# A transformed convolution in a transformer layer: where the taps' loads stand, and which products of a step come first

## The chip, the cores and the metric

The kernel runs on the eight cores of one Trainium2 chip; each core works on its own rows, without exchange. A core has TensorE (matrix products), VectorE, ScalarE and GpSimd (element-wise work), and SyncE (SP), which issues transfers to sixteen DMA engines. Each engine works through its own instructions in order and meets the others at semaphores. The metric is the time of the slowest core in microseconds.

## What is computed

A layer of two halves, each a residual around a normalised branch. The change touches only the first operation of the first half, a convolution of three taps along the sequence, from 4096 to 3072 channels:

```
x = layernorm(inputs)
x = conv_general_dilated(x, conv_w, window_strides=(1,), padding='SAME')   # conv_w: (3, 4096, 3072)
q, k, v = split(x, 3)
...            # heads, causal attention in blocks of 128, output and projection
x = inputs + layernorm(...)
...            # feed-forward: 4096 -> 11008 -> 4096 with a gate and low-rank parts
x = x + layernorm(...)
```

## The kernel before

**Input transform** (`pe_input_transform`, `v_input`, `s_input`). The rows come in nine windows of 116, as two DMAs of 1 MB each (L1569) into one of two buffers `xw`. VectorE takes the statistics of the next window (L763) and ScalarE normalises to bf16 (`xb`, L1235). TensorE multiplies each window by a small band matrix (L340), which gives five combinations of every five neighbouring rows; ScalarE copies 22 of the 32 channel chunks into `vt`, VectorE ten, in five copies (L756). From five combinations per three output rows, five products per three outputs replace the nine of a direct convolution.

**Convolution** (`pe_conv`, L374). The output channels are worked off in 24 *columns* of 128, each in four *steps* (`CJ` = 4) of 1024 input channels: 96 steps, counted by n. A step has five products of eight matrix instructions each, 128 x 128 by 342 columns, each product into its own PSUM bank. Two of them use a tap as it is, straight out of the loaded buffer `raw` (these are the taps' own products); three use sums of taps with factors, which are made in the kernel and lie in `gsum`. `raw` and `gsum` have three buffers each, so step n uses buffers n mod 3.

**The sums.** For every step ScalarE writes three multiples of taps (L1250 to L1253, into `gsum` and a buffer `gone`), and VectorE makes the three sums from them in five operations (`v_sums`, L782 to L790). For the first two steps GpSimd writes the multiples (L1683 to L1687), since ScalarE and VectorE are busy with the input. Both wait until the step three back, which read the same `gsum` buffer, has ended (`conv`).

**The refills.** SP loads the taps of step n (768 KB, `y_raw`, L1498) into `raw`. The first three loads stand in its queue behind the last input rows; later ones wait until the step three back has ended.

**The closing arithmetic.** When a column is through, ScalarE copies two of its banks (L1259 to L1262) and VectorE combines five banks into the output (`v_conv_out`, L798 to L810). In the queues of both it stands behind the multiples or sums of the *second* step of the next column. TensorE needs ScalarE's copies before the fourth product of the next column's first step, which writes into a bank that they read.

**Order.** All of it is written out by hand, engine by engine: VectorE's order in `v_input` and `v_conv`, SP's in `sync_prog`, TensorE's in `pe_conv`. In `v_input` the sums of the first two steps stand between the last statistics and the last five copies into `vt`. TensorE begins the convolution when all copies are made.

Of the kernel before, what the change touches and what calls it, by code (L numbers as in the profile page):

```python
# [12 lines left out]
ALU = mybir.AluOpType  # L13
# [20 lines left out]
NTR = NW * WP  # L34
# [8 lines left out]
CJ = 4  # L43
RAW_SLOTS = 3
HW_SLOTS = 4
SUM_SLOTS = 3
N_CONV = CC3 * CJ
# [64 lines left out]
def build_nc():  # L112
# [47 lines left out]
    vt = carve("vt", O_V, [128, 5 * DC * NTR], BF16).rearrange("p (i c t) -> p i c t", i=5, c=DC)  # L160
# [10 lines left out]
    ta, tb, tc = [carve(f"t{c}", O_T + i * 1376, [128, NTR], F32) for i, c in enumerate("abc")]  # L171
# [72 lines left out]
    def x_zero(t):  # L244
# [5 lines left out]
    B = [es.enter_context(nc.psum_tensor(f"bank{i}", [128, 512], F32)).ap() for i in range(8)]  # L250
    BT = [b.bitcast(BF16) for b in B]

    names = ("gp a_bn a_ag a_va a_sd a_ri a_nm a_ap a_mm a_ea a_ed gx gs_u gs_p gs conv cv_m cv_t cv_a cv_b cv_y "
             "cg cge vg vge pbu pbc sc mx ex rc pn pt ptc av avc wog woe "
             "pjg ev f_bn f_ag f_va f_sd f_ri f_nm f_add g_bn g_ag g_va g_sd g_ri g_nm g_ap g_av gt gtc "
             "sx sy xa xc xs xac m5 m2 c1 c2 s1 s2 r5 r2 ma mb k1 k2 fa fb f1 f2 si hid xd xdc xq xqc dn dqa dqb ds d5 d2 dwa dva dwb dvb dg dnt dtc "
# [89 lines left out]
    def cv_bank(cc, i):  # L346
        return B[(5 * cc + i) % 8]
# [7 lines left out]
    def pe_conv(pe):  # L355
        pe.wait_ge(S["a_ea"], NW * len(A_ACT_K))
        pe.wait_ge(S["a_ed"], NW * len(A_DVE_K))
        for cc in range(CC3):
            for j in range(CJ):
                n = cc * CJ + j  # L360
                w4 = raw[n % RAW_SLOTS].rearrange("p (g d m) -> p g d m", g=3, d=8)
                u4 = gsum[n % SUM_SLOTS].rearrange("p (g d m) -> p g d m", g=3, d=8)
                pe.wait_ge(RS[n % RAW_SLOTS], 16 * (n // RAW_SLOTS + 1))

                if j == 0 and cc >= 2:
                    pe.wait_ge(S["cv_y"], 3 * (cc - 1))
                pe.wait_ge(S["gs"], 2 * (n + 1))
                for i, (v, src) in enumerate(((1, u4[:, 0]), (2, u4[:, 2]), (3, u4[:, 1]), (0, w4[:, 1]), (4, w4[:, 0]))):

                    if i == 3 and j == 0 and cc >= 1:  # L370
                        pe.wait_ge(S["cv_t"], 3 * cc)
                    for d in range(8):
                        dc = j * 8 + d
                        m = pe.matmul(cv_bank(cc, i)[:, 0:NTR], src[:, d, :], vt[:, v, dc, :],  # L374
                                      start=(dc == 0), stop=(dc == DC - 1))
                    if i == 1 and j == CJ - 1:
                        m.then_inc(S["cv_m"], 1)
                m.then_inc(S["conv"], 1)

    def pe_heads(pe):  # L380
# [386 lines left out]
    def v_input(ve):  # L767
        v_window_stats(ve, 0)
        for w in range(NW):
            if w + 1 < NW:  # L770
                v_window_stats(ve, w + 1)
            else:
                v_sums(ve, 0)
                v_sums(ve, 1)
            v_transform_out(ve, w)

    def v_sums(ve, n):
# [15 lines left out]
    def v_conv_out(ve, cc):  # L793
        _, _, m3, m0, mi = [cv_bank(cc, i)[:, 0:NTR] for i in range(5)]
        y = xqkv[cc // 8][:, cc % 8, :]
        ve.wait_ge(S["cv_t"], 3 * (cc + 1))
        ve.wait_ge(S["conv"], CJ * (cc + 1))
        ve.scalar_tensor_tensor(tc[:, :], ta[:, :], 0.5, tc[:, :], op0=ALU.mult, op1=ALU.add).then_inc(S["cv_a"], 1)  # L798
        ve.scalar_tensor_tensor(tb[:, :], ta[:, :], 0.25, tb[:, :], op0=ALU.mult, op1=ALU.add).then_inc(S["cv_b"], 1)
        ve.wait_ge(S["cv_b"], 4 * cc + 1)  # L800
        ve.scalar_tensor_tensor(ta[:, :], ta[:, :], 0.75, tb[:, :], op0=ALU.mult, op1=ALU.add).then_inc(S["cv_b"], 1)
        ve.wait_ge(S["cv_a"], cc + 1)
        ve.scalar_tensor_tensor(y[:, 1::3], m3[:, 0:341], 2.0 / 9.0, tc[:, 0:341], op0=ALU.mult,
                                op1=ALU.add).then_inc(S["cv_y"], 1)
        ve.wait_ge(S["cv_b"], 4 * cc + 2)
        ve.scalar_tensor_tensor(ta[:, :], m3, 1.0 / 9.0, ta[:, :], op0=ALU.mult, op1=ALU.add).then_inc(S["cv_b"], 1)
        ve.scalar_tensor_tensor(tb[:, :], m3, 4.0 / 9.0, tb[:, :], op0=ALU.mult, op1=ALU.add).then_inc(S["cv_b"], 1)
        ve.wait_ge(S["cv_b"], 4 * cc + 4)
        ve.tensor_tensor(y[:, 0::3], ta[:, :], m0, op=ALU.add).then_inc(S["cv_y"], 1)
        ve.tensor_tensor(y[:, 2::3], tb[:, 0:341], mi[:, 0:341], op=ALU.add).then_inc(S["cv_y"], 1)  # L810

    def v_conv(ve):
        for n in range(2, N_CONV):
            v_sums(ve, n)
            if n % CJ == 1:
                v_conv_out(ve, n // CJ - 1)
        v_conv_out(ve, CC3 - 1)

# [675 lines left out]

    def y_raw(sy, n):
        if n >= RAW_SLOTS:
            sy.wait_ge(S["conv"], n - RAW_SLOTS + 1)
        sy.dma_start(raw[n % RAW_SLOTS][:, :],  # L1498
                     conv_s[n // CJ, :, (n % CJ) * 3072:(n % CJ + 1) * 3072]).then_inc(RS[n % RAW_SLOTS], 16)

# [63 lines left out]
    def sync_prog(sy):  # L1564
        for w in range(NW):
            for h in range(2):
                if w >= 2:
                    sy.wait_ge(S["a_ap"], 2 * (w - 2) + h + 1)
                sy.dma_start(xw[w % 2][:, h * 2048:(h + 1) * 2048],  # L1569
                             xs[w * 3 * WP:w * 3 * WP + 128, h * 2048:(h + 1) * 2048]).then_inc(XW[w % 2][h], 16)  # L1570
        for n in range(N_CONV):
            y_raw(sy, n)
        for c in range(HW_SLOTS):
            y_hw(sy, c)
# [282 lines left out]
```

## Time and profile before

| | us |
|---|---|
| time, median of 3 runs (4341.44 to 4344.21) | 4343.78 |
| the profiled execution, its own time | 4340.02 |
| its span, first to last instruction, slowest core (5) | 4338.5 |
| spans of the eight cores | 4321.9 to 4338.5 |
| TensorE busy in it | 4169.5 (96%) |
| VectorE busy | 2596.7 (60%) |
| ScalarE busy | 849.3 (20%) |
| input transform, first to last product of TensorE | 19.2 to 94.0 |
| convolution, first to last product | 107.7 to 698 |

All rows are of core 5, the slowest. The span is what the instructions cover; the execution's own time has 1.5 us around it. A busy TensorE is one that has an instruction in it, and the end of a matrix instruction is modelled, so a gap between two of them is shown a little shorter than the time that is lost. The granted clock is 1.00 at TensorE's upper level of 2.4 GHz and 0.50 at its lower of 1.2 GHz.

### The profile page before, as it was taken

What the parts mean: (1) busy time and instruction counts of PE and PEld (TensorE: products, weight loads), DVE (VectorE), ACT (ScalarE), POOL (GpSimd) and SP (SyncE); (2) the same over time, 40 slices, a digit from 0 to 9 for tenths busy, and PEclk for the clock granted to TensorE, in tenths of its full rate; (3) what the DMA queues carried; (4) which work ended last, traced back from release to release, by engine and by line L of the source; (5) the groups of instructions that cost most, each with busy time, mean ns of one, the idle gap of its engine ahead of it and who ended that gap; (6) DMA issues with size and microseconds to landing.
All of it is one profiled execution on the core that took longest, in us unless ns stands there. A gap on an engine that the chain in (4) does not pass through costs nothing.

```text
span 4338.5 us, 69433 instructions; the slowest of 8 cores (4321.9 to 4338.5 us)
## 1 busy us (share of the span) xinstructions
PE 4169.5 (96%) x25598; PEld 2406.4 (55%) x25598; DVE 2596.7 (60%) x5000; ACT 849.3 (20%) x1388; POOL 22.0 (1%) x18
## 2 busy tenths in 40 slices
PE   4999999899999999999999999999999999999995
PEld 3666665444444444444444444444448888588884
DVE  7677776588555555555455555555546666567665
ACT  7455552563000100001100001000000000010002
POOL 1000000000000000000000000000000000000000
PEclk7999999999999999999999999999999999999997
DMA  6334434264444444444444444444475655877778
GB/s 203 124 125 132 132 125 149 71 224 166 143 137 142 143 133 139 146 137 143 133 139 143 140 139 143 134 143 141 137 240 179 181 176 177 275 208 216 214 213 293
DMA packets 223875, 701.98 MB, mean 162 GB/s; under 512 B 20022, under 2 KB 36150, under 8 KB 214454
## 3 DMA queue, kind: packets, MB, share of 16 engines
q1 hardware_dynamic: 191596, 649.35, 48.1%
q10 hardware_dynamic: 31952, 48.18, 3.1%
q8 instruction: 215, 3.52, 0.3%
q14 instruction: 112, 0.92, 0.1%
HBM read 633.23 MB, written 64.23 MB: 161 GB/s over the span
## 4 chain that ended last, share of the span: by engine, by line
PE 83%; DVE 6%; DMA 5%; issue 3%; ACT 2%; POOL 0%; DVEq 0%; SPq 0%; ACTq 0%; POOLq 0%
PE bank L586 27%; PE bank L689 21%; PE bank L560 7%; PE bank L565 7%; PE bank L571 7%; PE bank L374 4%; PE bank L527 3%; PE bank L660 3%; DMA raw<-conv_s 3%; DMA wring<-dn_s 2%; DVE gsum L790 1%; PE bank L395 1%; DVE gsum L786 1%; PE bank L459 1%; PE bank L593 1%
## 5 line engine op out<-in xcount | busy, mean ns | idle before, releaser
L586 PE MATMUL bank<-xln,usb 128*128 128x512 bf16 x5504 | 1209.3, 379 | 1.6 <-DVE usb L1058 1.6
L586 PEld LDWEIGHTS bank<-xln,usb 128*128 128x128 bf16 x5504 | 535.1, 98 | 650.9 <-issue 11.6
L689 PE MATMUL bank<-hset,wsum 128*128 128x256 bf16 x6020 | 710.2, 273 | 0.0
L689 PEld LDWEIGHTS bank<-hset,wsum 128*128 128x128 bf16 x6020 | 590.5, 98 | 69.7
L1056 DVE TENSOR_TENSOR usb<-rawb 128x512 bf16<-128x512 bf16 x344 | 145.7, 424 | 463.3 <-PE bank L586 267.8
L374 PE MATMUL bank<-vt,gsum 128*128 128x342 bf16 x2304 | 355.5, 309 | 33.8 <-DVE gsum L790 20.1
L560 PE MATMUL bank<-sx,rawa 128*128 128x512 bf16 x1376 | 326.0, 380 | 0.1
L571 PE MATMUL bank<-sx,usa 128*128 128x512 bf16 x1376 | 325.1, 379 | 0.0
L565 PE MATMUL bank<-sx,rawa 128*128 128x512 bf16 x1376 | 325.1, 379 | 0.0
L689 PE MATMUL bank<-hset,wring 128*128 128x256 bf16 x2408 | 314.9, 273 | 7.6 <-DMA wring<-dn_s 7.4
L374 PEld LDWEIGHTS bank<-vt,gsum 128*128 128x128 bf16 x2304 | 223.4, 98 | 154.3 <-issue 41.9
L1141 DVE TENSOR_TENSOR wsum<-wring 128x512 bf16<-128x512 bf16 (+1 forms) x308 | 128.2, 416 | 287.7 <-DMA wring<-dn_s 280.4
L1067 DVE TENSOR_TENSOR wbuf<-bank,rfive 128x512 f32<-128x512 f32 x86 | 59.5, 692 | 373.2 <-PE bank L571 373.2
L1400 ACT COPY rfive<-bank 128x512 f32<-128x512 f32 x86 | 50.3, 585 | 1068.1 <-PE bank L560 1068.1
L689 PEld LDWEIGHTS bank<-hset,wring 128*128 128x128 bf16 x2408 | 232.3, 98 | 41.2 <-issue 14.8
L374 PE MATMUL bank<-vt,raw 128*128 128x342 bf16 x1536 | 241.0, 308 | 0.5 <-ACT tc L1262 0.5
L1057 DVE TENSOR_TENSOR usb<-rawb 128x1024 bf16<-128x1024 bf16 x344 | 235.4, 684 | 0.0
L565 PEld LDWEIGHTS bank<-sx,rawa 128*128 128x128 bf16 x1376 | 134.6, 98 | 162.3
L571 PEld LDWEIGHTS bank<-sx,usa 128*128 128x128 bf16 x1376 | 134.6, 98 | 162.4
L560 PEld LDWEIGHTS bank<-sx,rawa 128*128 128x128 bf16 x1376 | 127.5, 98 | 161.9 <-issue 20.0
L1142 DVE TENSOR_TENSOR wsum<-wring 128x1024 bf16<-128x1024 bf16 (+1 forms) x308 | 206.9, 672 | 0.0
L374 PEld LDWEIGHTS bank<-vt,raw 128*128 128x128 bf16 x1536 | 149.5, 97 | 77.0 <-issue 1.2
(185 smaller groups left out, 3913.5 us busy)
## 6 DMA issues: line engine op xcount, KB each, us to landing
wring<-dn_s SPq DMA_DIRECT2D x320, 512.0 KB, 3.9
rawb<-gu_s SPq DMA_DIRECT2D x258, 512.0 KB, 3.6
rawa<-gu_s SPq DMA_DIRECT2D x172, 512.0 KB, 4.5
raw<-conv_s SPq DMA_DIRECT2D x96, 768.0 KB, 4.3
rawb<-gu_s SPq DMA_DIRECT2D x86, 544.0 KB, 3.8
hid_d<-hstage ACTq DMA_DIRECT2D x43, 512.0 KB, 2.8
hset<-hid_d SPq DMA_DIRECT2D x20, 1024.0 KB, 10.4
xw<-xs SPq DMA_DIRECT2D x18, 1024.0 KB, 7.7
```

Of the source, the lines that this page charges most:

```text
L374: m = pe.matmul(cv_bank(cc, i)[:, 0:NTR], src[:, d, :], vt[:, v, dc, :], start=(dc == 0), stop=(dc == DC - 1))
L527: i = pe.matmul(B[e % 6][:, :], amix[b // 4][:, kc, (b % 4) * 128:(b % 4 + 1) * 128], pj[:, fb, kc, :], start=False, stop=(kc == 7))
L560: m = pe.matmul(M5[:, :], w[:, k // 4, 1, (k % 4) * 128:(k % 4 + 1) * 128], sx5[:, 8 * i + k, :], start=(i == 0 and k == 0), stop=(i == 1 ...
L565: m = pe.matmul(M2[:, :], w[:, k // 4, 0, (k % 4) * 128:(k % 4 + 1) * 128], sx2[:, 8 * i + k, :], start=(i == 0 and k == 0), stop=(i == 1 ...
L571: m = pe.matmul(M1[:, :], us1[n % U1_SLOTS][:, k // 4, (k % 4) * 128:(k % 4 + 1) * 128], sx1[:, 8 * i + k, :], start=(i == 0 and k == 0), ...
L586: m = pe.matmul(bank[:, :], u2(n, quad)[:, k * 128:(k + 1) * 128], rhs[:, 4 * i + k, :], start=(i == 0 and k == 0), stop=False)
L660: m = pe.matmul(bank[:, :], w[:, o:o + 128], hset[g][:, i * 1792 + kh * 512:i * 1792 + kh * 512 + 512], start=(g == 0 and i == 0 and kh == ...
L689: m = pe.matmul(bank[:, h * 256:(h + 1) * 256], src[:, q * c * 128 + i * 128:q * c * 128 + (i + 1) * 128], hset[g][:, i * 1792 + s * 256:i ...
L1056: ve.tensor_tensor(u2(n, 3), w2(n, 3), w2(n, 0), op=ALU.add).then_inc(S["s2"], 1)
L1057: ve.tensor_tensor(u[:, 0:1024], w[:, 1024:2048], w[:, 0:1024], op=ALU.subtract).then_inc(S["s2"], 1)
L1141: ve.tensor_tensor(s[:, 0:k], w[:, 0:k], w[:, k:2 * k], op=ALU.add).then_inc(S["ds"], 1)
L1142: ve.tensor_tensor(s[:, k:3 * k], w[:, 2 * k:4 * k], w[:, 0:2 * k], op=ALU.subtract).then_inc(S["ds"], 1)
```

## The change

The diff has five parts, all inside the input transform and the convolution.

- SP issues the loads of the first three steps' taps behind the input rows of the fifth, seventh and ninth window, no longer all three behind the ninth.
- VectorE makes only the first step's sums ahead of its last five copies; the second step's come first in `v_conv`.
- TensorE's order of the five products depends on the step: in the first step of a column as before (three with sums, two with taps); in the second and third the taps' own products come first; in the fourth they come between the second and the third product with sums. The wait for the sums moves in front of the first product that uses them.
- A new counter `cv_r` rises when the taps' last product of a step is done, in all steps but a column's first. The refill of a buffer waits for that, and for the sums of the same taps, no longer for the end of the step; where the old step is a column's first, it waits for its end.
- To free a semaphore, two counters of the closing arithmetic become one; its operations and their order stay.

```diff
                pe.wait_ge(RS[n % RAW_SLOTS], 16 * (n // RAW_SLOTS + 1))
...
-                pe.wait_ge(S["gs"], 2 * (n + 1))
-                for i, (v, src) in enumerate(((1, u4[:, 0]), (2, u4[:, 2]), (3, u4[:, 1]), (0, w4[:, 1]), (4, w4[:, 0]))):
+                prods = ((0, 1, u4[:, 0]), (1, 2, u4[:, 2]), (2, 3, u4[:, 1]), (3, 0, w4[:, 1]), (4, 4, w4[:, 0]))
+                order = (0, 1, 2, 3, 4) if j == 0 else (0, 1, 3, 4, 2) if j == CJ - 1 else (3, 4, 0, 1, 2)
+                for i in order:
+                    bank, v, src = prods[i]
+                    if i == 0:
+                        pe.wait_ge(S["gs"], 2 * (n + 1))
...
+                    if i == 4 and order[-1] != 4:
+                        m.then_inc(S["cv_r"], 1)
                 m.then_inc(S["conv"], 1)
...
             else:
                 v_sums(ve, 0)
-                v_sums(ve, 1)
             v_transform_out(ve, w)
...
-        for n in range(2, N_CONV):
+        for n in range(1, N_CONV):
             v_sums(ve, n)
-            if n % CJ == 1:
+            if n > 1 and n % CJ == 1:
                 v_conv_out(ve, n // CJ - 1)
...
         if n >= RAW_SLOTS:
-            sy.wait_ge(S["conv"], n - RAW_SLOTS + 1)
+            p = n - RAW_SLOTS
+            sy.wait_ge(S["gs"], 2 * (p + 1))
+            if p % CJ == 0:
+                sy.wait_ge(S["conv"], p + 1)
+            else:
+                sy.wait_ge(S["cv_r"], p - p // CJ)
...
+            if w in (4, 6, 8):
+                y_raw(sy, w // 2 - 2)
-        for n in range(N_CONV):
+        for n in range(RAW_SLOTS, N_CONV):
             y_raw(sy, n)
```

Line numbers of the changed kernel are higher by 6 to 16 from `pe_conv` on (L374 becomes L380, L790 becomes L798, L1498 becomes L1512).

TensorE, the first four steps of the convolution and the start of the fifth, before (`raw_51` to `raw_53` and `gsum_54` to `gsum_56` are the three buffers of each):

```order
L374 MATMUL bank<-vt,gsum_54 128x342 x24
L374 MATMUL bank<-vt,raw_51 128x342 x16
L374 MATMUL bank<-vt,gsum_55 128x342 x24
L374 MATMUL bank<-vt,raw_52 128x342 x16
L374 MATMUL bank<-vt,gsum_56 128x342 x24
L374 MATMUL bank<-vt,raw_53 128x342 x16
L374 MATMUL bank<-vt,gsum_54 128x342 x24
L374 MATMUL bank<-vt,raw_51 128x342 x16
L374 MATMUL bank<-vt,gsum_55 128x342 x24
```

and now:

```order
L380 MATMUL bank<-vt,gsum_54 128x342 x24
L380 MATMUL bank<-vt,raw_51 128x342 x16
L380 MATMUL bank<-vt,raw_52 128x342 x16
L380 MATMUL bank<-vt,gsum_55 128x342 x24
L380 MATMUL bank<-vt,raw_53 128x342 x16
L380 MATMUL bank<-vt,gsum_56 128x342 x24
L380 MATMUL bank<-vt,gsum_54 128x342 x16
L380 MATMUL bank<-vt,raw_51 128x342 x16
L380 MATMUL bank<-vt,gsum_54 128x342 x8
L380 MATMUL bank<-vt,gsum_55 128x342 x24
```

Steps two and three now open with 16 products on `raw`, and step four splits its 24 products on sums into 16 and 8 around the 16 on `raw`; the first step of the next column (`gsum_55`, `raw_52`) is as it was.

SP's queue from the last input windows to the first refills, before:

```order
L1569 DMA xw_47<-xs 128x2048 [waits sem_a_ap] x2
L1569 DMA xw_48<-xs 128x2048 [waits sem_a_ap] x2
L1569 DMA xw_47<-xs 128x2048 [waits sem_a_ap] x2
L1498 DMA raw_51<-conv_s 128x3072
L1498 DMA raw_52<-conv_s 128x3072
L1498 DMA raw_53<-conv_s 128x3072
L1498 DMA raw_51<-conv_s 128x3072 [waits sem_conv]
L1498 DMA raw_52<-conv_s 128x3072 [waits sem_conv]
```

and now:

```order
L1512 DMA raw_51<-conv_s 128x3072
L1583 DMA xw_48<-xs 128x2048 [waits sem_a_ap] x2
L1583 DMA xw_47<-xs 128x2048 [waits sem_a_ap] x2
L1512 DMA raw_52<-conv_s 128x3072
L1583 DMA xw_48<-xs 128x2048 [waits sem_a_ap] x2
L1583 DMA xw_47<-xs 128x2048 [waits sem_a_ap] x2
L1512 DMA raw_53<-conv_s 128x3072
L1512 DMA raw_51<-conv_s 128x3072 [waits sem_gs,sem_conv]
L1512 DMA raw_52<-conv_s 128x3072 [waits sem_gs,sem_cv_r]
L1512 DMA raw_53<-conv_s 128x3072 [waits sem_gs,sem_cv_r]
L1512 DMA raw_51<-conv_s 128x3072 [waits sem_gs,sem_cv_r]
L1512 DMA raw_52<-conv_s 128x3072 [waits sem_gs,sem_conv]
```

The first two loads of taps moved up between input windows, the third stayed behind the last; of four refills in a row three wait for `cv_r` and one for `conv`.

VectorE at the end of the input transform, before (the row with `x5` is the last window's copies into `vt`):

```order
L782 TENSOR_TENSOR gsum_54<-raw_51 128x1024
L785 TENSOR_TENSOR gsum_54<-gsum_54,gone 128x1024
L786 TENSOR_TENSOR gsum_54<-gsum_54,gone 128x1024
L788 TENSOR_TENSOR gsum_54<-gsum_54,raw_51 128x1024
L790 TENSOR_TENSOR gsum_54<-gsum_54,raw_51 128x2048
L782 TENSOR_TENSOR gsum_55<-raw_52 128x1024
L785 TENSOR_TENSOR gsum_55<-gsum_55,gone 128x1024
L786 TENSOR_TENSOR gsum_55<-gsum_55,gone 128x1024
L788 TENSOR_TENSOR gsum_55<-gsum_55,raw_52 128x1024
L790 TENSOR_TENSOR gsum_55<-gsum_55,raw_52 128x2048
L756 CAST vt<-bank 128x2x5x38 x5
```

and now:

```order
L790 TENSOR_TENSOR gsum_54<-raw_51 128x1024
L793 TENSOR_TENSOR gsum_54<-gsum_54,gone 128x1024
L794 TENSOR_TENSOR gsum_54<-gsum_54,gone 128x1024
L796 TENSOR_TENSOR gsum_54<-gsum_54,raw_51 128x1024
L798 TENSOR_TENSOR gsum_54<-gsum_54,raw_51 128x2048
L765 CAST vt<-bank 128x2x5x38 x5
L790 TENSOR_TENSOR gsum_55<-raw_52 128x1024
L793 TENSOR_TENSOR gsum_55<-gsum_55,gone 128x1024
L794 TENSOR_TENSOR gsum_55<-gsum_55,gone 128x1024
L796 TENSOR_TENSOR gsum_55<-gsum_55,raw_52 128x1024
L798 TENSOR_TENSOR gsum_55<-gsum_55,raw_52 128x2048
```

The second step's five operations moved behind the copies.

## Rows read from the trace of the kernel before

**Rows 1.** Order of time, 60 to 160 us: start us, us, engine, line, instructions, wait.

```profile
83.92 2.77 POOL L1683 TENSOR_SCALAR gsum<-raw 128x1024 bf16<-128x1024 bf16 x1 [80.51 <-DMA raw<-conv_s]
...
88.08 0.68 DVE L782 TENSOR_TENSOR gsum<-raw 128x1024 bf16<-128x1024 bf16 x1
...
88.64 5.35 PE L340 MATMUL bank<-bandbuf,xb 116*128 116x190 bf16 x32 [3.46 <-ACT xb L1235]
...
92.47 2.77 POOL L1683 TENSOR_SCALAR gsum<-raw 128x1024 bf16<-128x1024 bf16 x1
...
92.49 1.55 DVE L785 TENSOR_TENSOR gsum<-gsum,gone 128x1024 bf16<-128x1024 bf16 x1 [3.73 <-POOL gone L1687]
...
104.91 2.39 DVE L756 CAST vt<-bank 128x380 bf16<-128x380 f32 x5
...
107.66 5.28 PE L374 MATMUL bank<-vt,gsum 128*128 128x342 bf16 x24 [13.67 <-DVE vt L756]
```

**Rows 2.** Waits of TensorE, 120 to 700 us: total us, times, longest.

```profile
PE bank L374 <- DVE gsum L790: 20.1, 23, 1.3
PE bank L374 <- ACT tc L1262: 0.5, 2, 0.3
```

**Rows 3.** Order of time of TensorE alone, 300 to 350 us: steps of one column.

```profile
312.23 3.69 PE L374 MATMUL bank<-vt,gsum 128*128 128x342 bf16 x24
...
315.76 2.51 PE L374 MATMUL bank<-vt,raw 128*128 128x342 bf16 x16
...
319.02 3.68 PE L374 MATMUL bank<-vt,gsum 128*128 128x342 bf16 x24 [0.75 <-DVE gsum L790]
...
336.65 3.69 PE L374 MATMUL bank<-vt,gsum 128*128 128x342 bf16 x24
```

**Rows 4.** Order of time of ScalarE and VectorE in the same column.

```profile
305.05 1.06 ACT L1250 ACTIVATE gsum<-raw 128x1024 bf16<-128x1024 bf16 x1 [4.09 <-DMA raw<-conv_s]
...
308.11 0.69 DVE L785 TENSOR_TENSOR gsum<-gsum,gone 128x1024 bf16<-128x1024 bf16 x1 [2.33 <-ACT gone L1253]
...
310.90 1.06 ACT L1250 ACTIVATE gsum<-raw 128x1024 bf16<-128x1024 bf16 x1 [1.68 <-DMA raw<-conv_s]
...
314.70 0.72 DVE L810 TENSOR_TENSOR xq<-tb,bank 128x341 bf16<-128x341 f32 x1
...
317.66 1.22 DVE L790 TENSOR_TENSOR gsum<-gsum,raw 128x2048 bf16<-128x2048 bf16 x1
...
317.83 1.06 ACT L1250 ACTIVATE gsum<-raw 128x1024 bf16<-128x1024 bf16 x1 [3.98 <-DMA raw<-conv_s]
...
322.70 1.22 DVE L790 TENSOR_TENSOR gsum<-gsum,raw 128x2048 bf16<-128x2048 bf16 x1
```

**Rows 5.** Loads of taps: issued 312.3 to 312.8; 120 to 700; 73.3 to 74.6.

```profile
raw<-conv_s SPq DMA_DIRECT2D x1, 768.0 KB, 5.2
...
DMA to landing us min/median/max: 4.0/4.3/6.2
...
raw<-conv_s SPq DMA_DIRECT2D x3, 768.0 KB, 12.5
```

**Rows 6.** Window table: busy PE, PEld, DVE, ACT, POOL; granted clock, DMA share, GB/s.

```profile
45.10:53.80 8.70, 5.14 (x32) 3.97 (x32) 7.99 (x18) 8.33 (x15) 0.00 (x0) 0.70 0.72 241
```

**Rows 7.** Order of time of VectorE: statistics of the sixth and eighth window.

```profile
53.42 4.83 DVE L763 BATCH_NORM_STATS2 st<-xw 128x6 f32<-128x512 f32 x8
...
70.75 4.83 DVE L763 BATCH_NORM_STATS2 st<-xw 128x6 f32<-128x512 f32 x8
```

**Rows 8.** Second halves of those windows' rows, issued at 47.1 and 64.4: us to landing.

```profile
xw<-xs SPq DMA_DIRECT2D x1, 1024.0 KB, 7.8
...
xw<-xs SPq DMA_DIRECT2D x1, 1024.0 KB, 8.4
```

**Rows 9.** Window table as in rows 6, around the convolution's start.

```profile
93.90:97.30 3.40, 0.09 (x1) 0.00 (x0) 3.40 (x5) 0.60 (x2) 3.32 (x2) 1.00 0.00 0
...
107.60:111.00 3.40, 3.34 (x12) 1.79 (x13) 3.24 (x5) 0.00 (x0) 0.00 (x0) 0.50 0.00 0
```

More of the change, by code:

```diff
@@ L251, in build_nc @@
     BT = [b.bitcast(BF16) for b in B]
-    names = ("gp a_bn a_ag a_va a_sd a_ri a_nm a_ap a_mm a_ea a_ed gx gs_u gs_p gs conv cv_m cv_t cv_a cv_b cv_y "
+    names = ("gp a_bn a_ag a_va a_sd a_ri a_nm a_ap a_mm a_ea a_ed gx gs_u gs_p gs conv cv_r cv_m cv_t cv_b cv_y "
              "cg cge vg vge pbu pbc sc mx ex rc pn pt ptc av avc wog woe "
@@ L373, in pe_conv @@
                         dc = j * 8 + d
-                        m = pe.matmul(cv_bank(cc, i)[:, 0:NTR], src[:, d, :], vt[:, v, dc, :],
+                        m = pe.matmul(cv_bank(cc, bank)[:, 0:NTR], src[:, d, :], vt[:, v, dc, :],
                                       start=(dc == 0), stop=(dc == DC - 1))
@@ L797, in v_conv_out @@
         ve.wait_ge(S["conv"], CJ * (cc + 1))
-        ve.scalar_tensor_tensor(tc[:, :], ta[:, :], 0.5, tc[:, :], op0=ALU.mult, op1=ALU.add).then_inc(S["cv_a"], 1)
+        ve.scalar_tensor_tensor(tc[:, :], ta[:, :], 0.5, tc[:, :], op0=ALU.mult, op1=ALU.add).then_inc(S["cv_b"], 1)
         ve.scalar_tensor_tensor(tb[:, :], ta[:, :], 0.25, tb[:, :], op0=ALU.mult, op1=ALU.add).then_inc(S["cv_b"], 1)
-        ve.wait_ge(S["cv_b"], 4 * cc + 1)
+        ve.wait_ge(S["cv_b"], 5 * cc + 2)
         ve.scalar_tensor_tensor(ta[:, :], ta[:, :], 0.75, tb[:, :], op0=ALU.mult, op1=ALU.add).then_inc(S["cv_b"], 1)
-        ve.wait_ge(S["cv_a"], cc + 1)
+        ve.wait_ge(S["cv_b"], 5 * cc + 1)
         ve.scalar_tensor_tensor(y[:, 1::3], m3[:, 0:341], 2.0 / 9.0, tc[:, 0:341], op0=ALU.mult,
                                 op1=ALU.add).then_inc(S["cv_y"], 1)
-        ve.wait_ge(S["cv_b"], 4 * cc + 2)
+        ve.wait_ge(S["cv_b"], 5 * cc + 3)
         ve.scalar_tensor_tensor(ta[:, :], m3, 1.0 / 9.0, ta[:, :], op0=ALU.mult, op1=ALU.add).then_inc(S["cv_b"], 1)
         ve.scalar_tensor_tensor(tb[:, :], m3, 4.0 / 9.0, tb[:, :], op0=ALU.mult, op1=ALU.add).then_inc(S["cv_b"], 1)
-        ve.wait_ge(S["cv_b"], 4 * cc + 4)
+        ve.wait_ge(S["cv_b"], 5 * cc + 5)
         ve.tensor_tensor(y[:, 0::3], ta[:, :], m0, op=ALU.add).then_inc(S["cv_y"], 1)
```

## The prediction

> **What bounds the kernel now.** I read the waits of TensorE first, over the input transform and convolution (0 to 700 us of the span), then the order of time at the two places they name. TensorE is nearly always busy, so only time in which it stands still can be won. In this stretch it stands still in three ways. Its waits for the input rows' normalisation lie inside the input transform, whose pace VectorE sets; the change doesn't shorten them. One long wait of 13.67 us lies between the last transform product and the first convolution product [rows 1]. And there are 23 waits of 0.6 to 1.3 us, 20.1 us together, for the last of the tap sums (L790), with two small ones for ScalarE's copies (L1262) [rows 2]. They come once in every column of output channels, each time ahead of its third step: in the column shown the step due after 315.76 starts at 319.02, while the others follow without a gap [rows 3]. Everything behind the convolution runs relative to its end, so a microsecond won here should reach the end.
>
> **How large the column stall really is.** 24 products take 3.53 us (312.23 to 315.76), 0.147 us each; the 16 after them take 2.35 us, a step 5.87 us [rows 3]. So step 3 was due at 318.11 and started at 319.02: 0.91 us lost, where the row says 0.75, because the modelled end of the last product covers 0.16. The sum is therefore 20.1 + 23 x 0.16 = 23.8 us, and the two small waits are 0.5 + 2 x 0.16 = 0.8 us [rows 2]. Check: four steps without a stall take 23.49 us, the column 24.42 us (312.23 to 336.65) [rows 3].
>
> **Where that stall comes from.** Followed back in the same column [rows 4]. The sums of step 3 end at 317.66 + 1.22. They could not start before 315.4, because the column's closing arithmetic (L798 to L810, ending at 314.70 + 0.72) stands ahead of them on VectorE. That began when the sums of step 2 were done, some 3 us after 308.11, and these had waited 2.33 us for ScalarE, which had waited 4.09 us for the taps and began at 305.05. The taps' buffer is refilled when the step that last read it, three steps back, has ended. The median refill lands 4.3 us later [rows 5]. The stall is thus a late buffer, paid two queues further on.
>
> **The change, refills.** In steps 2 and 3 of a column the taps' own products now run first and release the buffer after 16 of 40 products, 24 x 0.147 = 3.5 us earlier; in step 4 after 32, 1.2 us earlier; in step 1 at its end, as before. The refill for step 2 is released by a step 3, so it comes 3.5 us sooner. ScalarE's other condition, the sum buffer of three steps back, falls at the end of that same step, two steps before 312.23 at 300.5, and 4.6 us passed from there to 305.05, so the whole 3.5 us counts. The sums of step 2 then end at 307.6 instead of 311.1, the closing arithmetic (free to run from the last column's end at 306.4) at 312.0 instead of 315.4. The refill for step 3 is released by a step 4, so ScalarE starts at 309.7 instead of 310.90 [rows 4], is done 2.9 us later, and the sums end near 315.8. They are wanted later too: step 3 opens with 16 products that need no sums, so its need is 318.1 + 2.35 = 320.5. With 4.6 us of room the 23.8 us go. The copies that caused the two small waits follow step 2's refill on ScalarE and move 3.5 us as well: 0.8 us more.
>
> **What is late next.** The fourth step still wants its sums first, and its refill is released by a first step, as before. In the column shown, the refill issued 0.24 us after 312.23 took 5.2 us to land [rows 5], ScalarE began at 317.83 and the sums ended at 322.70 + 1.22 = 323.92 [rows 4]. Without the stall this step is due at 312.23 + 2 x 5.873 = 323.98, and TensorE needs 0.14 us from the sums' end. So a landing of 5.1 us just fits: the median of 4.3 leaves 0.8 us, the longest, 6.2, costs 1.1 [rows 5]. Bounds for the 23 steps: nothing, and 4 us if most land near 5.3. I take 1.2, since the median row is the typical one and a few land above 5.1. SP's new waits (on the sums, then on the release) come in the order in which they fire, so no refill is queued behind a later event. TensorE's waits move inside the step and are met long before. The merged counter in the closing arithmetic orders the same instructions: nothing.
>
> **The change, start.** Now GpSimd gets the first taps at 83.92, needs three operations per step at 2.77 us, and VectorE waits for them twice before it can make the last five transform copies, at 104.91; TensorE starts 107.66 [rows 1]. With the loads behind windows 5 and 7 GpSimd's first multiples are ready long before 88.08, where VectorE is free. One set of sums then takes 0.6 us for each of four operations and 1.2 us for the last: until 91.7. The copies need the transform's product 24 of 32, at 88.64 + 0.75 x 5.35 = 92.65, so the sums cost nothing. Five copies take 2.39 us, to 95.04, and TensorE follows 0.36 us later, as in the row: 95.40. Gain 12.26 us. The second set of sums (about 3.7 us) moves behind the copies, under the first step's 5.9 to 7.5 us of products.
>
> Two corrections. GpSimd's last multiple now runs beside the first sums. In the one overlap of before, an operation of VectorE that began with one of GpSimd took 1.55 us instead of 0.69 (L785 beside L1683) [rows 1, 4]: 0.9 us, still inside the cover that ends at 92.65.
>
> The Trainium skill has a harsher rule (SBUF — State Buffer, Who interferes with whom): a VectorE operation with two SBUF inputs and a GpSimd operation that reads SBUF exclude each other for a whole instruction. The row above shows 0.9 us and not 2.8, but only once; the rule's result is a rival below.
>
> The input rows also share the queue with the taps. A window's 2 MB keep the DMA engines 0.72 busy [rows 6], so 768 KB more take 0.27 of 8.7 us, 2.4 us, and the window is full; of the three loads queued at once before, the first was used at 83.92 and the second landed at about 86.4 [rows 1, 5], 2.5 us apart. The second half of window 6 lands at 47.1 + 7.8 = 54.9 and is wanted at 53.42 + 2.42 = 55.8; that of window 8 at 64.4 + 8.4 = 72.8 and is wanted at 73.2 [rows 7, 8]. So rows come late by between 0 and 2.5 - 0.9 plus 2.5 - 0.4, 3.7 us in all. I take 1.0, nearer the lower end, since the queue stands idle for 0.28 of each window and part of the load fits there.
>
> The clock may give something back. At 107.66 the granted clock is 0.50 and 24 products take 5.28 us instead of 3.69; just behind the transform it was 1.00 (93.9 to 97.3), unused [rows 1, 3, 9]. A start at 95.4 falls into that stretch: 0 to 1.6 us, I take 0.75.
>
> **The sum.** Start 12.26 - 1.0 + 0.75 = 12.0; columns 23.8 + 0.8 - 1.2 = 23.4; together 35.4 us. The profiled execution took 4340.0 us (span 4338.5 and 1.5 around it), so 4304.6. The median of the runs is 3.8 us above it: **4308**. A measurement can tell about 0.2% (8.7 us) from no change.
>
> **The rivals.** *GpSimd blocks VectorE outright* (the rule above): the sums end at 91.7 + 2.8, the copies start 1.85 us later, 4310. *The input rows pay for the taps*: all 3.7 us and no clock gain, so the start brings 8.6 less something for later windows, 6 in all: 4314. For it speaks the full queue, against it the idle share. *The stall moves to the fourth step*: refills for steps 4 and 1 are now issued 2.3 us apart (release at step 1's end and 16 products into step 2), and if that stretches the first to 5.6 us, 23 x 0.5 = 11.5 us are lost: 4320. *It doesn't do what it says in the columns*: VectorE's queue holds step 3 back whatever the refill does, and only the start is won: 4332. Against it stands the chain above, where each link waited for the one before. *Slower*: the two refills are served side by side, and the first lands with the second, at 7.3 us. Each column then loses 2.2 us at its fourth step, 51 us, against 36.6 won: 4358. From a landing of 6.7 us on, the kernel would lose. Against it: of three loads queued within 1 us the first came 2.5 us ahead of the second.
>
> The Trainium skill agrees with that (DMA: Bandwidth & Descriptors, Queues, rings and completion order): each DMA engine takes a ring's descriptors in their order.
>
> **How the numbers follow.** Forecast 0.68, blocked VectorE 0.10, input rows 0.08, moved stall 0.06, no gain in columns 0.03, between these and the last, near no change, 0.03, slower 0.02. Faster by over 0.2% is all but the last two: 0.95. The forecast's own bounds are 12.26 + 1.6 + 24.6 = 38.5 and 12.26 - 3.7 + 20.6 = 29.2 us; from the median, and with 3 us of run-to-run scatter below, 4302 to 4315. Taking in the moved stall: **4302 to 4320**.
>
> **What would show it.** Right: the wait between the last transform product and the first convolution product falls from 13.7 to about 2 us, the row of 20.1 us for the tap sums falls to about 1 us and is left in fourth steps, and the load waits of VectorE's statistics grow by about 1 us. A wait of GpSimd or VectorE of 2 to 3 us near 90 would show the blocking; landings of 5 us and more in the convolution would show the moved stall. The forecast fails if columns still last 24.4 us, or if TensorE starts the convolution after 98.

## Result, and the profile after

The changed kernel takes **4305.7 us** against 4342.6 us: a ratio of 0.9916, 95% interval 0.9902 to 0.9930. The prediction was 4308 (4302 to 4320), faster. In some executions of these kernels the cores of one die or of both show a lower granted clock and the time is up to some 800 us longer (one of the four of the changed kernel took 4561 us); those are left out of all times and ratios here.

First the page of the changed kernel: the span, TensorE's busy time, and two groups of instructions and transfers (line, engine, operation, count; busy us, mean ns; idle us before, releaser; for the transfers KB and us to landing).

```profile
span 4304.1 us, 69275 instructions; the slowest of 8 cores (4291.4 to 4304.1 us)
...
PE 4147.4 (96%) x25347; PEld 2404.8 (56%) x25598; DVE 2599.1 (60%) x5000; ACT 848.8 (20%) x1388; POOL 21.4 (0%) x18
...
L380 PE MATMUL bank<-vt,gsum 128*128 128x342 bf16 x2304 | 353.0, 310 | 2.2 <-DVE vt L765 1.5
...
raw<-conv_s SPq DMA_DIRECT2D x96, 768.0 KB, 4.4
```

The span fell from 4338.5 to 4304.1 us. The slowest core is now core 4, not 5, and the rows below are of core 4. TensorE works as much as before (core 5 was busy for 4169.5 us and now is for 4161.0); over all its products with sums it stands idle for only 2.2 us. Where this time was before, its waits tell (total us, times, longest; first from 0 to 120 us, then from 120 to 700):

```profile
PE bank L340 <- ACT xb L1243: 48.1, 9, 19.1
PE bank L380 <- DVE vt L765: 1.5, 1, 1.5
...
PE bank L380 <- DVE gsum L798: 0.8, 1, 0.8
```

The wait of 13.67 us at the convolution's start [rows 1] is 1.5 us. Of the 23 waits for the sums, 20.1 us together, and the two for ScalarE's copies [rows 2] one of 0.8 us is left. The first row, the waits for the input rows, lies ahead of both and is not what changed.

The order of time at the start answers to rows 1, and two rows of statistics to rows 7:

```profile
50.25 2.77 POOL L1699 TENSOR_SCALAR gsum<-raw 128x1024 bf16<-128x1024 bf16 x1 [46.84 <-DMA raw<-conv_s]
...
62.78 2.47 DVE L772 BATCH_NORM_STATS2 st<-xw 128x6 f32<-128x512 f32 x4 [0.28 <-DMA xw<-xs]
65.64 2.47 DVE L772 BATCH_NORM_STATS2 st<-xw 128x6 f32<-128x512 f32 x4 [0.39 <-DMA xw<-xs]
...
89.68 0.68 DVE L790 TENSOR_TENSOR gsum<-raw 128x1024 bf16<-128x1024 bf16 x1
90.23 5.35 PE L340 MATMUL bank<-bandbuf,xb 116*128 116x190 bf16 x32 [3.63 <-ACT xb L1243]
...
91.72 3.08 POOL L1703 TENSOR_SCALAR gone<-raw 128x1024 bf16<-128x1024 bf16 x1 [17.41 <-DVE gsum L794]
92.08 2.06 DVE L798 TENSOR_TENSOR gsum<-gsum,raw 128x2048 bf16<-128x2048 bf16 x1
94.30 2.39 DVE L765 CAST vt<-bank 128x380 bf16<-128x380 f32 x5 [0.16 <-PE bank L340]
97.05 6.48 PE L380 MATMUL bank<-vt,gsum 128*128 128x342 bf16 x24 [1.47 <-DVE vt L765]
```

GpSimd has the first taps at 50.25 instead of 83.92. VectorE's sums end at 94.14, and the copies (L765) then wait 0.16 us more, for the last window's product and not for GpSimd. TensorE follows them. The statistics now wait for rows: 0.28 and 0.39 us.

A column of the convolution, in order of time (rows 3 and 4 answer to it). A step is 40 products; the second step of this column begins at 318.10, in the middle of the 32 products from 315.75:

```profile
307.51 1.06 ACT L1258 ACTIVATE gsum<-raw 128x1024 bf16<-128x1024 bf16 x1 [1.96 <-DMA raw<-conv_s]
...
310.56 0.69 DVE L793 TENSOR_TENSOR gsum<-gsum,gone 128x1024 bf16<-128x1024 bf16 x1 [0.80 <-ACT gone L1261]
...
315.75 4.86 PE L380 MATMUL bank<-vt,raw 128*128 128x342 bf16 x32
...
317.15 0.73 DVE L818 TENSOR_TENSOR xk<-tb,bank 128x341 bf16<-128x341 f32 x1
...
320.45 3.69 PE L380 MATMUL bank<-vt,gsum 128*128 128x342 bf16 x24
320.53 1.22 DVE L798 TENSOR_TENSOR gsum<-gsum,raw 128x2048 bf16<-128x2048 bf16 x1
...
323.97 2.51 PE L380 MATMUL bank<-vt,raw 128*128 128x342 bf16 x16
...
326.32 3.98 PE L380 MATMUL bank<-vt,gsum 128*128 128x342 bf16 x26
```

ScalarE begins step 2's multiples at 307.51, 10.6 us ahead of that step; before it was 305.05 against a step at 312.23 [rows 3, 4], 7.2 us. The closing arithmetic ends at 317.88, and step 3's sums at 320.53 + 1.22 = 321.75. They are wanted at 326.32, behind the taps' own 16 products: 4.6 us of room where 0.9 us were short.

### The profile page after: what moved, and what is told of

Same layout as the page of the kernel before. It is cut to its first block, busy times and chain, and to the rows that moved or that the text cites. A ratio compares the mean times of both kernels' runs of the same rounds, so it can differ in the third digit from the quotient of the medians.

```text
span 4304.1 us, 69275 instructions; the slowest of 8 cores (4291.4 to 4304.1 us)
## 1 busy us (share of the span) xinstructions
PE 4147.4 (96%) x25347; PEld 2404.8 (56%) x25598; DVE 2599.1 (60%) x5000; ACT 848.8 (20%) x1388; POOL 21.4 (0%) x18
## 4 chain that ended last, share of the span: by engine, by line
PE 93%; DVE 2%; DMA 2%; issue 1%; ACT 1%; DVEq 0%; SPq 0%; ACTq 0%
PE bank L595 28%; PE bank L698 21%; PE bank L380 13%; PE bank L569 7%; PE bank L580 7%; PE bank L574 7%; PE bank L669 3%; PE bank L536 3%; PE bank L404 1%; DMA wring<-dn_s 1%; DMA xw<-xs 1%; PE bank L468 1%; PE bank L602 1%; PE bank L428 0%; DVE p_bf L877 0%
## 5 line engine op out<-in xcount | busy, mean ns | idle before, releaser
L380 PE MATMUL bank<-vt,gsum 128*128 128x342 bf16 x2304 | 353.0, 310 | 2.2 <-DVE vt L765 1.5
L380 PEld LDWEIGHTS bank<-vt,gsum 128*128 128x128 bf16 x2304 | 225.4, 98 | 118.3 <-issue 2.9
L380 PE MATMUL bank<-vt,raw 128*128 128x342 bf16 x1536 | 237.2, 308 | 0.0
L380 PEld LDWEIGHTS bank<-vt,raw 128*128 128x128 bf16 x1536 | 149.7, 97 | 75.9
```

The lines of the kernel that those rows point to most:

```text
L380: m = pe.matmul(cv_bank(cc, bank)[:, 0:NTR], src[:, d, :], vt[:, v, dc, :], start=(dc == 0), stop=(dc == DC - 1))
```

## Experiments

Two stretches were changed, each in two ways at once: at the start the loads and the second sums; in the columns the release of the buffers and the order of the products. The runs take these apart. All times in the table are means over the eight cores of one profiled execution: when the last input-transform product and the first convolution product start; how long the convolution lasts, from its first product's start to its last one's; TensorE's idle time, summed over the 24 columns, in third and fourth steps, and in the middle of steps (for ScalarE's copies); and the time of the run, the median where there are several. Row 4 is the second of two profiled runs of that kernel.

| kernel | last transform product | first conv. product | convolution | idle, third steps | fourth | mid-step | us |
|---|---|---|---|---|---|---|---|
| before | 93.0 | 107.3 | 588.4 | 22.4 | 0.0 | 0.2 | 4342.6 |
| changed | 95.1 | 96.9 | 566.2 | 0 | 1.1 | 0.1 | 4305.7 |
| 1 order alone | 95.0 | 96.7 | 566.9 | 0 | 0.7 | 1.6 | 4305.4 |
| 2 refill alone | 94.5 | 96.4 | 564.9 | 0 | 0.5 | 0.1 | 4304.2 |
| 3 start alone | 94.5 | 96.4 | 589.3 | 23.8 | 0.2 | 0.3 | 4329.7 |
| 4 columns alone | 94.6 | 108.9 | 566.9 | 0 | 1.0 | 0.1 | 4316.9 |
| 5 loads alone | 94.2 | 99.6 | 566.9 | 0 | 1.0 | 0.1 | 4310.0 |
| 6 sums alone | 94.3 | 100.1 | 567.0 | 0 | 1.1 | 0.1 | 4308.4 |
| 7 one load early | 94.4 | 96.3 | 566.2 | 0 | 1.6 | 0.1 | 4304.8 |
| 8 fourth refill late | 95.1 | 96.9 | 606.1 | 0 | 40.5 | 0.2 | 4346.2 |
| 9 first step too | 94.8 | 96.4 | 565.3 | 0 | 0.0 | 0.1 | 4306.5 |
| changed, again | 94.6 | 96.3 | 565.8 | 0 | 1.2 | 0.1 | 4305.8 |

The theory: the two stretches add up; in the columns either half is enough, the earlier refill or the later need; the start needs both halves. The rivals: the refill alone does it, as the prediction's chain put the weight; or the stall has only moved, and the fourth step is about to take its place.

**1. The order alone.** Products in the new order, refills released at a step's end as before.

```diff
-            p = n - RAW_SLOTS
-            sy.wait_ge(S["gs"], 2 * (p + 1))
-            if p % CJ == 0:
-                sy.wait_ge(S["conv"], p + 1)
-            else:
-                sy.wait_ge(S["cv_r"], p - p // CJ)
+            sy.wait_ge(S["conv"], n - RAW_SLOTS + 1)
```

> The changed kernel, but every refill of the taps' buffer waits for the end of the step three back again, as before the change; the new order of the products, the later wait for the sums and the new start stay. Two things were changed together in the columns: the buffer is released earlier, and the third step wants its sums 16 products (2.35 us) later. Theory A (either is enough): before, the third step's sums ended 0.9 us too late, so a need that is 2.35 us later leaves 1.4 us of room without any earlier refill; the wait for the last sum stays near 1 us in all, the convolution lasts 566 us from first to last product as in the changed kernel (mean of the cores), the time is 4306 within 5 us. Theory B (the earlier refill does it): the third step still waits in every column, 20 us of waits, a convolution of 588 us, 4328.

The idle time in third steps is gone, without the refill. What is left are the copies, since ScalarE still gets its taps late (waits of TensorE, 120 to 720 us, slowest core):

```profile
PE bank L380 <- ACT tc L1270: 1.4, 2, 0.7
```

In a column of that core step 3's sums end at 325.83 and are wanted at 327.31: 1.5 us of room, about 2.35 us of later need less the 0.91 us that were short. The later need is enough.

**2. The refill alone.** The order and the refill as in the changed kernel, but all sums are awaited at a step's start.

```diff
+                pe.wait_ge(S["gs"], 2 * (n + 1))
                 for i in order:
                     bank, v, src = prods[i]
-                    if i == 0:
-                        pe.wait_ge(S["gs"], 2 * (n + 1))
```

> The changed kernel, but TensorE waits for the sums at the start of every step, as before the change; the order of the products, the earlier release of the buffer and the new start stay. Theory A (either is enough): the refill that comes 3.5 us earlier moves the third step's sums to 2.2 us ahead of its start, so the convolution lasts 566 us and the time is 4306 within 5 us. Theory C (only the later need does it, the chain through VectorE's queue doesn't move with the refill): the third step waits about 0.9 us in each of 23 columns, a convolution of 588 us, 4328.

No idle time in third steps either, and the copies are in time (0.1 us). In a column of its slowest core the sums end at 321.77 and the step starts at 323.92: 2.1 us of room. What is left on that core is a single wait, at a fourth step:

```profile
PE bank L379 <- DVE gsum L797: 0.7, 1, 0.7
```

So each half alone removes the stall; they do not add. The earlier refill also clears the copies, which cost 1.6 us a core in run 1. The ratio to before is 0.990 (0.985 to 0.995), no different from the changed kernel's.

**3. The start alone.** Refills and order as before.

```diff
-                order = (0, 1, 2, 3, 4) if j == 0 else (0, 1, 3, 4, 2) if j == CJ - 1 else (3, 4, 0, 1, 2)
+                order = (0, 1, 2, 3, 4)
...
-            p = n - RAW_SLOTS
-            sy.wait_ge(S["gs"], 2 * (p + 1))
-            if p % CJ == 0:
-                sy.wait_ge(S["conv"], p + 1)
-            else:
-                sy.wait_ge(S["cv_r"], p - p // CJ)
+            sy.wait_ge(S["conv"], n - RAW_SLOTS + 1)
```

> Only the start of the change: taps loaded between the input windows, the second step's sums behind the last copies; the order of the products and the refills are those of before. If the two halves of the change add up: the first convolution product at about 97 us (mean of the cores; 107.3 before, 96.9 in the changed kernel), 23 waits for the last sum with about 20 us, a convolution of 588 us, 4343 - 10.4 = 4332 within 5 us. If the gain of the start is given back in the columns (an earlier start with the same refills): over 30 us of waits for the sums and 4340 or more.

The row of the sums is back as it was, 23 waits (slowest core):

```profile
PE bank L380 <- DVE gsum L798: 20.5, 23, 1.3
```

Ratio 0.9963 (0.9937 to 0.9989). Between the medians of this comparison, 4341.6 and 4329.7 us, lie 12 us, which come from the start.

**4. The columns alone.** Loads and sums of the start as before.

```diff
+                v_sums(ve, 1)
...
-        for n in range(1, N_CONV):
+        for n in range(2, N_CONV):
...
-            if w in (4, 6, 8):
-                y_raw(sy, w // 2 - 2)
+            if w == NW - 1:
+                for n in range(RAW_SLOTS):
+                    y_raw(sy, n)
```

> Only the columns of the change: new order, later wait for the sums, earlier refills; the first three loads stand behind the last input rows and both first sums ahead of the last copies, as before. If the halves add up: the first convolution product at about 107 us, a convolution of 566 us with about 1 us of waits for the sums, all in fourth steps, and 4343 - 22.2 = 4320 within 5 us. If the columns' gain needs the new start: waits for the sums in third steps remain, 4330 or more.

The first execution took 4341.0 us, and its columns had no waits. But on cores 0 and 1 TensorE ran slower; the window table (busy time and count of PE, PEld, DVE, ACT, POOL; granted clock, DMA share, GB/s) of cores 0 and 2:

```profile
107.00:200.00 93.00, 92.71 (x519) 57.13 (x520) 56.70 (x85) 39.04 (x45) 0.00 (x0) 0.80 0.33 102
...
107.00:200.00 93.00, 89.84 (x594) 58.76 (x595) 63.72 (x97) 44.63 (x51) 0.00 (x0) 0.96 0.39 123
```

TensorE was busy nearly throughout in both, with 519 products against 594 at a granted clock of 0.80 against 0.96. Cores 0 and 1 needed 592 us for the convolution, the other six 568 as planned. The time of this execution therefore doesn't say whether the halves add; its second run does.

> The columns of the change alone a second time, since two cores of the first profile ran their columns at a lower granted clock. If the halves add up: first convolution product at about 108 us, a convolution of 567 us, 4320 within 5 us; if not, 4330 or more.

4319.8, 4316.2 and 4316.9 us; ratio 0.994 (0.992 to 0.996), some 26 us. The start's wait is back at 14.2 us (slowest core, then the fourth steps' share from 120 us on):

```profile
PE bank L380 <- DVE vt L765: 14.2, 1, 14.2
...
PE bank L380 <- DVE gsum L799: 3.1, 4, 1.6
```

12 and 26 make 38 us against 36.9 for both together, which is the same within the runs' scatter: the two stretches add.

**5. The loads alone.** Early loads, but both sets of sums ahead of the copies.

```diff
+                v_sums(ve, 1)
...
-        for n in range(1, N_CONV):
+        for n in range(2, N_CONV):
```

> The changed kernel, but VectorE makes the second step's sums ahead of its last five copies again; the early loads stay. It splits the gain of the start. Theory D (the early loads alone don't do it: GpSimd's last multiple waits for the first sums and the second sums wait for it): GpSimd's last multiple ends about 3 us after the first sums, the second sums take 3.0 us from there, the copies follow, and TensorE starts the convolution about 3.6 us later than in the changed kernel, at 100.5 us (mean of the cores; 96.9 there, 107.3 before). Theory E (what GpSimd gets early is all that counts): 97 us. The columns as in the changed kernel.

TensorE starts 5.4 us behind the last transform product instead of 1.8. VectorE's queue on the slowest core shows it:

```profile
93.64 0.68 DVE L791 TENSOR_TENSOR gsum<-raw 128x1024 bf16<-128x1024 bf16 x1
94.47 0.69 DVE L794 TENSOR_TENSOR gsum<-gsum,gone 128x1024 bf16<-128x1024 bf16 x1 [0.16 <-POOL gone L1704]
...
97.42 2.38 DVE L765 CAST vt<-bank 128x380 bf16<-128x380 f32 x5
```

The second sums, 93.64 to 97.5, stand ahead of the copies.

**6. The sums alone.** Late loads, but the second sums behind the copies.

```diff
-            if w in (4, 6, 8):
-                y_raw(sy, w // 2 - 2)
+            if w == NW - 1:
+                for n in range(RAW_SLOTS):
+                    y_raw(sy, n)
```

> The changed kernel, but the first three loads stand behind the last input rows, as before; only the second step's sums stay behind the last copies. Theory D: GpSimd needs 8.5 us from 83.9, the first sums end near 96.3, the five copies 2.4 us later, TensorE starts at 98.7 us (mean), 8.5 us earlier than before, so that the early loads bring no more than 2 us of the changed kernel's 10.4; the last product of the input transform is back at 93.0 us, from 95.1 in the changed kernel, since no taps stand ahead of input rows. Theory E (the early loads carry the gain): 104 us or later. Theory F (the last transform product is late for another reason than the taps' loads): it stays near 95 us.

TensorE starts 5.7 us behind the last transform product. Here GpSimd is late, and VectorE waits for it with the copies behind:

```profile
85.98 2.77 POOL L1700 TENSOR_SCALAR gsum<-raw 128x1024 bf16<-128x1024 bf16 x1 [82.57 <-DMA raw<-conv_s]
...
94.56 1.56 DVE L793 TENSOR_TENSOR gsum<-gsum,gone 128x1024 bf16<-128x1024 bf16 x1 [4.04 <-POOL gone L1704]
...
98.38 2.38 DVE L765 CAST vt<-bank 128x380 bf16<-128x380 f32 x5
```

So of the 12.4 us that the start won, each half alone brings 8.5 to 8.8 us. They overlap, and only both bring the last 3.6 to 4.0. The absolute times of the expectation missed: the last transform product did not come back to where the first profile of before had it, though the loads were late again.

**7. One load early.** Only the first step's taps come early, the other two behind the last window.

```diff
-            if w in (4, 6, 8):
-                y_raw(sy, w // 2 - 2)
+            if w == 4:
+                y_raw(sy, 0)
+            if w == NW - 1:
+                y_raw(sy, 1)
+                y_raw(sy, 2)
```

> The changed kernel, but only the first step's taps are loaded between the input windows (behind the fifth); the second and the third step's stand behind the ninth. If the loads delay the input rows in proportion, half of the 2.1 us: the last transform product at 94.0 us (mean; 93.0 before, 95.1 in the changed kernel) and the first convolution product at 95.9 us, with nothing new that waits: GpSimd gets the second taps at 84 to 85 us and has its two first multiples of them done by 90. If the delay doesn't come from the loads: 95.1 and 96.9.

The start is as good as the changed kernel's, 1.9 us behind the last transform product: of the early loads it needs only the first. The expected shift of the input rows didn't show: 94.4 lies among 93.0 to 94.6 of the kernels with all loads late and 94.2 to 95.1 of those with all loads early.

**8. The fourth step's refill later.** It waits until the second step of the next column has used its taps, 2.35 us after the end of the first, by which it was released.

```diff
             if p % CJ == 0:
-                sy.wait_ge(S["conv"], p + 1)
+                sy.wait_ge(S["cv_r"], p + 1 - (p + 1) // CJ)
```

> The changed kernel, but the refill for a column's fourth step waits for the taps' own products of the step after the one that frees it, so that it is issued 16 products, 2.35 us, later. It measures the room that the fourth step has. By the chain of the prediction (a landing of 5.1 us just fits, 4.4 is usual in the changed kernel, so 0.7 us of room): the fourth step waits 1.6 us in each of 24 columns, about 38 us of waits for the last sum, a convolution of 604 us instead of 566, 4343. If there is room of 2 us or more, or another engine's queue sets the fourth step: under 10 us of waits and under 4316.

All 24 columns now wait at their fourth step, 40.5 us in a core's mean, and the kernel is back at 4346 us. The slowest core's row of waits, and one column in its order of time:

```profile
PE bank L380 <- DVE gsum L798: 38.0, 24, 3.9
...
319.30 3.68 PE L380 MATMUL bank<-vt,gsum 128*128 128x342 bf16 x24
...
322.79 1.22 DVE L798 TENSOR_TENSOR gsum<-gsum,raw 128x2048 bf16<-128x2048 bf16 x1
...
324.16 2.51 PE L380 MATMUL bank<-vt,gsum 128*128 128x342 bf16 x16 [1.17 <-DVE gsum L798]
```

40.5 / 24 = 1.69 us a column for 2.35 us of delay, so the fourth step had 0.66 us of room in the mean (the prediction's estimate for the median landing was 0.8). The changed kernel's own trace agrees: there the fourth step's last sums end 0.78 us ahead of the product that uses them, in the mean, and 0.14 us of that is needed. It is the tightest place of the changed kernel, and it holds; its third steps have 4 us or more in the mean, and ScalarE's copies end 4 us ahead of their need.

**9. The first step too.** The first step's taps first as well, and its buffer released there: the fourth step's refill comes earlier.

```diff
-                order = (0, 1, 2, 3, 4) if j == 0 else (0, 1, 3, 4, 2) if j == CJ - 1 else (3, 4, 0, 1, 2)
+                order = (0, 1, 3, 4, 2) if j == CJ - 1 else (3, 4, 0, 1, 2)
...
-            if p % CJ == 0:
-                sy.wait_ge(S["conv"], p + 1)
-            else:
-                sy.wait_ge(S["cv_r"], p - p // CJ)
+            sy.wait_ge(S["cv_r"], p + 1)
```

> The changed kernel, but the first step of a column also runs the taps' own products first, so that every refill for a fourth step comes 3.5 us earlier. It goes after what is left: about 1 us of waits for the last sum in fourth steps. If the chain holds: no waits for the last sum are left (0.0 to 0.3 us), and the first step now depends on ScalarE's copies at its start instead of 24 products in; in the changed kernel these end about 0.5 us before that point, so waits for them of 0 to 5 us in all appear; 4306 within 5 us. If the copies are later than that: 23 waits of 1 us and more, 4325 or more.

The fourth steps' 1.1 us are gone; 0.6 us appear in first steps (these stand at a step's start, so in no column of the table). 4306.5 us, a single time: no gain that can be measured.

**The changed kernel again**, on the chip of runs 4 (the repetition) and 9.

> The changed kernel again, beside the two others on the same chip: 4306 within 3 us, with 0 to 3 us of waits for the last sum per core, all in fourth steps.

4303.9 and 4307.7 us, ratio 0.9915 (0.9895 to 0.9935): the result repeats. No variant beats it by more than this scatter.

## Why the prediction was right, step by step

It was made from core 5's trace, so core 5 of the two profiles is compared first. There the start came from 107.66 to 96.64, 11.0 us earlier (predicted 11.26, without the clock's term). The convolution took 566.2 instead of 590.2 us, 24.0 less (23.4 and 0.75 for the clock predicted), so its last product starts 35.0 us earlier (35.4). Over all eight cores the mean is 32.6: 10.4 and 22.2.

- **The stall, 23.8 us: right.** TensorE's idle time at core 5's third steps was 23.8 us by its gaps; it is zero. The mean of the cores was 22.4, which is most of why they won less than core 5.
- **Its cause: half told.** The chain was right: ScalarE's start is 3.4 us earlier against its step (3.5 predicted), and the room 4.6 us as predicted. But the prediction counted the refill and the later need together and told the stall as "a late buffer". Runs 1 and 2 show that either alone would have done. The reason is size: 0.91 us were short, the one brings some 3 and the other 2.35.
- **The two small waits: right.** They belong to the refill: without it they are 1.6 us a core (run 1), with it 0.1 (run 2).
- **What is late next, 1.2 us: right** (1.1). Run 8 confirms the margin behind it.
- **The start, 12.26 us: right.** From the last transform product to the first convolution product it was 14.2 us and is 1.8, in the mean: 12.4. Core 0 starts the convolution at 98.36, behind the 98 that the prediction took for a sign of failure, but 1.8 us behind its last transform product, which starts late, at 96.54.
- **The input rows, 1.0 us: right in size, not well measured.** The last transform product starts 2.1 us later in the profile of after than in that of before. Of this, 0.6 us is there at the first transform product already (18.8 and 19.4 us in the cores' mean), ahead of everything that was changed. Much of the rest is scatter between executions: over four profiles with late loads the mean is 94.0, over eight with early loads 94.7, and the difference of 0.7 is no larger than the spread within either set. The sign that the prediction named is clearer: VectorE's waits for input rows from 45 us on grow from 0.06 to 1.00 us a core; over the same four and eight profiles they are 0.3 (0.06 to 0.65) and 0.8 (0.54 to 1.14). Expectations 6 and 7, which took 2.1 for a fixed price, missed for that reason.
- **The clock, 0.75 us: right in the mean, by luck.** The first 60 products take 10.15 us in the cores' mean instead of 10.80, so 0.65; but from 8.8 to 11.6 by core (below). On core 5, from whose rows it was predicted, it gave nothing: 10.47 us instead of 10.41.
- **GpSimd beside VectorE, 0.9 us: right in size.** On core 4 the last of the first sums, L798, took 2.06 instead of 1.22 us beside GpSimd's L1703: 0.84 us, and the copies then waited 0.16 us for the transform's product anyway. Six other cores show the same 2.06, and core 7 none of it. The 0.9 us was read from one row; before has more such overlaps, with smaller delays (below). By the Trainium skill's rule (SBUF — State Buffer, Who interferes with whom), the one that issues second waits for the other's whole instruction, here up to 2.77 us; no row of VectorE shows that.
- **The rivals.** Nothing moved into the fourth step beyond the 1.1 us. The refill issued 2.35 us behind another does land later, 5.3 against 4.3 us (below), but that is the second one, and the fourth step waits for the first; that one lands after 4.46 us in the mean of the cores' medians, against 4.3. So the first is not held back to the second's landing, and the slower case was wrong (from which row its 7.3 us comes, the prediction doesn't say). It agrees with the Trainium skill's note that each DMA engine takes a ring's descriptors in order (DMA: Bandwidth & Descriptors, Queues, rings and completion order). That VectorE's queue holds step 3 back whatever the refill does, run 2 rules out.
- **Behind the convolution.** Its rest takes 3635.0 us in the cores' mean, before 3635.6; on one core it ranges over 8 to 14 us in the thirteen profiled executions. Core 5's fell by 8.2 us and core 4 is last now. This scatter, and not a term of the sum, lies between 34.3 us (the two profiled executions) and 36.9 (the medians).

## What to carry to other kernels

Where a stall returns once a round, measure how much is short before choosing a cure: here 0.9 us, and either a buffer released 3.5 us earlier or an operand needed 2.35 us later was enough. Inside a step, the products that use the loaded data as it is can go first: they free the buffer early and put off the need for what is derived from it. Where two things stand in one chain ahead of a start, as loads and second sums here, their gains overlap, and a test of each alone shows neither's share of the sum.

## What the hardware showed beside this

**One gap, three clocks.** All cores of the changed kernel begin the convolution 1.6 to 1.9 us after the start of their last transform products, but TensorE's clock goes on differently. The window table of core 1 and of core 4, each from 97.6 to 101.0:

```profile
97.60:101.00 3.40, 3.40 (x25) 2.27 (x24) 3.40 (x6) 1.06 (x1) 0.00 (x0) 1.00 0.00 0
...
97.60:101.00 3.40, 3.40 (x14) 1.78 (x13) 3.40 (x6) 1.45 (x2) 0.00 (x0) 0.50 0.00 0
```

Busy throughout in both, 25 products at a granted clock of 1.00 against 14 at 0.50, that is 2.4 against 1.2 GHz. The first 60 products take 8.8 us on cores 1 and 6, which keep the upper level, 10.1 to 10.5 on five cores, which run some ten of them at the lower one, and 11.6 on core 4, which runs about twenty so. What decides it, no run here shows.

**A transfer close behind another.** Over the changed kernel's refills (us to landing, shortest, median, longest, core 4):

```profile
DMA to landing us min/median/max: 4.1/4.4/6.5
```

By the step that they are for, the median is 4.3 to 4.5 us for second, third and fourth steps, and 5.3 for first steps, whose refill is issued 2.35 us behind the fourth's; before the change, with refills a whole step apart, first steps had 4.3. In run 9, where the refills are evenly apart again, all four are at 4.4 to 4.5. The first of the close pair pays little, the second 1 us.

**Two engines on the same memory.** Where VectorE was slowed by GpSimd in the changed kernel, GpSimd was slowed too: 3.08 us for L1703 instead of 2.77. On core 7 VectorE's operation kept its time and GpSimd's took 4.21 us: 1.44 us more, close to the 1.58 us from its start to the end of VectorE's operation. A delayed operation of VectorE, in contrast, does not wait for GpSimd's end. Core 2 of before:

```profile
87.69 2.77 POOL L1684 TENSOR_SCALAR gsum<-raw 128x1024 bf16<-128x1024 bf16 x1
...
88.21 1.06 DVE L782 TENSOR_TENSOR gsum<-raw 128x1024 bf16<-128x1024 bf16 x1
```

GpSimd's operation keeps its 2.77 us here; VectorE's, 0.68 us alone, ends 1.58 us after GpSimd's start. In the profile of before, one that begins 0.02 us after GpSimd's (L785, core 5), 0.52 (this one) or 0.85 us (L782, core 6) ends 1.57 to 1.58 us after GpSimd's start, and one that begins 0.95 or 1.30 us after it (L782, cores 1 and 5) keeps its 0.68 us. There the delay is what is left of the first 0.9 us of GpSimd's 2.77, so a late beginning costs less, and the prediction's 0.9 us is the case of beginning together. Why only this part, no run here shows.
